# Scatters of the routed rows in another order, two at a time, and 24 of 64 moved into the routed stage

## What was changed

The 64 scatters are sent by choice instead of by token tile: the choice with the lowest expert (k = 3) of all 16 token tiles first, then k = 2, 1, 0. At most two are under way, where there were four. The first 40 are sent in the dispatch, the other 24 in the routed stage, by GpSimd, behind the load of the weights of expert 2 and ahead of the load of those of expert 3. A semaphore counts finished passes (one choice of all token tiles). A tile of expert e waits for min(e, 3) + 1 passes before it is turned: SyncE loads that number for each tile. The first two tiles are turned in the dispatch, after passes 1 and 2. `rows` now lives through the routed stage, and half of the buffer for raw weights lies in it.

```diff
-ABREAST = 4
+class Scatters:
+    ABREAST, EARLY = 2, 40
+
+    def __init__(self, nc, ctx, rows, index, slot_rows):
+        self.nc, self.rows, self.index, self.slot_rows = nc, rows, index, slot_rows
+        self.sends = [(t, k) for k in reversed(range(TOPK)) for t in range(NT)]
+        ...
+    def send(self, pool, first, count):
+        for m in range(first, count):
+            t, k = self.sends[m]
+            lane = self.sent[m % self.ABREAST]
+            if m >= self.ABREAST:
+                pool.wait_ge(lane, 16 * (m // self.ABREAST))
+            if m >= NT + self.ABREAST - 1 and m % NT == self.ABREAST - 1:
+                pool.sem_inc(self.passes, 1)
+            self.nc.gpsimd.indirect_dma_start(
+                out=self.slot_rows, out_offset=bass.IndirectOffsetOnAxis(ap=self.index[:, t, k:k + 1], axis=0),
+                in_=self.rows[:, t, :, :].rearrange("p h d -> p (h d)"), in_offset=None
+            ).then_inc(lane, 16)
+
+    def finish(self, pool):
+        for lane in self.sent:
+            pool.wait_ge(lane, 16 * len(self.sends) // self.ABREAST)
+        pool.sem_inc(self.passes, 1)
...
 # dispatch, SyncE
             for dram, pair, loaded in first_pairs:
                 sp.dma_start(pair, dram).then_inc(loaded, 16)
+            for s in range(2):
+                sp.wait_ge(scatters.passes, s + 1)
+                sp.dma_start_transpose(xt[:, s, :, :], slot_rows[s * P:(s + 1) * P, :]).then_inc(x_loaded[s], 16)
 # dispatch, GpSimd
             pool.wait_ge(milestones, ROUTED)
-            for m, (t, k) in enumerate(sends):
-                ... (64 scatters, four lanes)
-            for lane in sent:
-                pool.wait_ge(lane, 16 * len(sends) // ABREAST)
+            scatters.send(pool, 0, scatters.EARLY)
 # dispatch, VectorE
+            step(nc.vector.tensor_scalar(route["needs"][:, :], owner[:, :], float(TOPK - 1), 1.0, ALU.min, ALU.add))
 # routed stage
-        raw_w = sb("raw_w", [P, 2, WC], F32)
-        xt = sb("xt", [P, 2, 2 * DC, P], F16)
+        raw_w = [sb("raw_w", [P, WC], F32)[:, :],
+                 rows[:, :, :, :].rearrange("p t h d -> p (t h d)")[:, 0:2 * WC].bitcast(F32)]
 # routed stage, SyncE
-            for s in range(2):
-                turn_rows(s, s)
             n = turns(sp)
             with sp.Fori(0, n) as i:
                 for s in range(2):
                     sp.wait_ge(ab_done, 2 * i + s + 1)
                     sp.sem_inc(slot_free, 1)
+                    need = sp.value_load(route["needs"][0:1, bass.ds(2 * i + 2 + s, 1)], min_val=1, max_val=TOPK)
+                    sp.wait_ge(scatters.passes, need)
+                    sp.sem_inc(slot_free, 1)
                     turn_rows(s, 2 * i + 2 + s)
 # routed stage, GpSimd
             for share in range(LOADS):
                 load_raw(2, share)
+            scatters.send(pool, scatters.EARLY, len(scatters.sends))
+            scatters.finish(pool)
             pool.wait_ge(raw_loaded[0], 16 * LOADS)
             for share in range(LOADS):
                 load_raw(3, share)
             for e in range(2, E):
                 ... (wait for expert e - 2, cast, 16 subtracts, loads of expert e + 2)
```

More of the change, by code:

```diff
@@ L1454, in add, with route_and_share @@
                                      ALU.add).then_inc(self.added, 1)
-ABREAST = 4
-def route_and_share(nc, split, sems, ident, x_sb, moments, xn, rows, route, wg_dram, we_dram, slot_rows, first_pairs):
+class Scatters:
[3 more added lines that the diff above has]
+        self.sends = [(t, k) for k in reversed(range(TOPK)) for t in range(NT)]
+        self.sent = [ctx.enter_context(nc.semaphore(f"sc_sent{n}")) for n in range(self.ABREAST)]
+        self.passes = ctx.enter_context(nc.semaphore("sc_passes"))
+    def send(self, pool, first, count):
[14 more added lines that the diff above has]
+        pool.sem_inc(self.passes, 1)
+def route_and_share(nc, split, sems, ident, x_sb, moments, xn, rows, route, wg_dram, we_dram, slot_rows, scatters, first_pairs,
+                    xt, x_loaded):
     with ExitStack() as ctx:
@@ L1514, in route_and_share @@
         SHIFTED, CHOSEN, ROUTED = 1, 2, 3
-        sent = [sem(f"sent{n}") for n in range(ABREAST)]
         block = ctx.enter_context(nc.Block())
@@ L1534, in _ @@
                                     base=0, pattern=[[1, P]], channel_multiplier=-1).then_inc(made, 1)
-            sends = [(t, k) for t in range(NT) for k in range(TOPK)]
             for n in range(shared.by_pool):
@@ L1678, in _, with routed_experts @@
             shared.scalar(act)
-def routed_experts(nc, ident, route, we_dram, w, pairs_loaded, slot_rows, slot_outs, jobs):
+def routed_experts(nc, ident, route, we_dram, w, pairs_loaded, rows, xt, x_loaded, scatters, slot_rows, slot_outs, jobs):
     SHARES, LOADS = 16, 4
@@ L1705, in routed_experts @@
         jobs_loaded, jobs_done = sem("jobs_loaded"), sem("jobs_done")
-        x_loaded, y_stored = [sem("x_loaded0"), sem("x_loaded1")], [sem("y_stored0"), sem("y_stored1")]
+        y_stored = [sem("y_stored0"), sem("y_stored1")]
         a_done, ab_done, gate_ready, h_ready, slot_free = (
@@ L1737, in load_raw @@
                 at = slice(share * (WC // LOADS), (share + 1) * (WC // LOADS))
-                pool.dma_start(raw_w[:, e % 2, at], we_dram[e, :, at]).then_inc(raw_loaded[e % 2], 16)
+                pool.dma_start(raw_w[e % 2][:, at], we_dram[e, :, at]).then_inc(raw_loaded[e % 2], 16)
             for e in range(2):
@@ L1753, in _ @@
                 pool.wait_ge(raw_loaded[e % 2], 16 * LOADS * (e // 2))
-                nc.gpsimd.tensor_copy(w[:, e % 2, 0, :], raw_w[:, e % 2, :]).then_inc(w_high, 1)
+                nc.gpsimd.tensor_copy(w[:, e % 2, 0, :], raw_w[e % 2]).then_inc(w_high, 1)
                 pool.wait_ge(w_high, e - 1)
@@ L1757, in _ @@
                     at = slice(share * (WC // SHARES), (share + 1) * (WC // SHARES))
-                    nc.gpsimd.tensor_tensor(w[:, e % 2, 1, at], raw_w[:, e % 2, at], w[:, e % 2, 0, at], ALU.subtract
+                    nc.gpsimd.tensor_tensor(w[:, e % 2, 1, at], raw_w[e % 2][:, at], w[:, e % 2, 0, at], ALU.subtract
                                             ).then_inc(w_low, 1)
@@ L1993, in decoder_block @@
                 "pairs": sf("fx_pairs", [1, 1], I32),
+                "needs": sf("fx_needs", [1, TILES], I32),
             }
@@ L1996, in decoder_block @@
             pairs_loaded = [ffn.enter_context(nc.semaphore(f"pairs_loaded{k}")) for k in range(2)]
-            with nc.sbuf_tensor("fx_rows", [P, NT, 2, D], F16) as rows:
-                route_and_share(nc, split, sems, ident, x_sb, moments, xn, rows, route, a["wg"], a["we"], slot_rows,
-                                [(we_pairs[e], w[:, e, :, :], pairs_loaded[e]) for e in range(2)])
+            xt = sf("fx_xt", [P, 2, 2 * DC, P], F16)
+            x_loaded = [ffn.enter_context(nc.semaphore(f"x_loaded{k}")) for k in range(2)]
+            rows = sf("fx_rows", [P, NT, 2, D], F16)
+            scatters = Scatters(nc, ffn, rows, route["index"], slot_rows)
+            route_and_share(nc, split, sems, ident, x_sb, moments, xn, rows, route, a["wg"], a["we"], slot_rows, scatters,
+                            [(we_pairs[e], w[:, e, :, :], pairs_loaded[e]) for e in range(2)], xt, x_loaded)
             combine_and_share(nc, sems, x_sb, xn, route, a["we"], slot_outs, a["out"],
-                              lambda jobs: routed_experts(nc, ident, route, a["we"], w, pairs_loaded, slot_rows, slot_outs, jobs))
+                              lambda jobs: routed_experts(nc, ident, route, a["we"], w, pairs_loaded, rows, xt, x_loaded,
+                                                          scatters, slot_rows, slot_outs, jobs))
 def laid_out(inputs):
```

## The program it belongs to

```python
x = x + _L0_attn_ref(_layernorm(x), w_qkv, w_out)
x = x + _L0_xattn_ref(_layernorm(x), ctx_2048, ctx_2048, ...)
x = x + _L0_ffn_ref(_layernorm(x), Wg, W1, W3, W2, Ws1, Ws3, Ws2)

def _moe_forward(x, Wg, W1, W3, W2, Ws1, Ws3, Ws2):   # E = 16, TOPK = 4, G = 4, TOPK_G = 2
    scores = softmax(xt @ Wg.T)
    sg = scores.reshape(T, G, E // G)
    gidx = top_k(sg.max(axis=-1), TOPK_G)[1]          # two of four groups
    gmask = one_hot(gidx, G).sum(axis=1) > 0
    masked = where(gmask[:, :, None], sg, -inf).reshape(T, E)
    topi = top_k(masked, TOPK)[1]                     # four experts a token
    weights = take_along_axis(scores, topi, axis=1)
    combine = zeros((T, E)).at[arange(T)[:, None], topi].add(weights)
    h = silu(einsum('td,eid->eti', xt, W1)) * einsum('td,eid->eti', xt, W3)
    y = einsum('etd,te->td', einsum('eti,edi->etd', h, W2), combine)
    z = silu(xt @ Ws1.T) * (xt @ Ws3.T) @ Ws2.T
    return y + z
```

## Where the time went without the edit

| | |
|---|---|
| time, median of 3 | 1784.39 us |
| profiled execution's own time | 1797.91 us |
| its span | 1796.0 us |
| scatters issued by GpSimd | 1068.2 to 1150.2 us of the span |
| first transpose issued | 1205.0 us |
| last transpose issued | 1664.9 us |
| TensorE busy | 1473.7 us, 82% |
| VectorE, ScalarE, GpSimd busy | 58%, 35%, 39% |

### Its profile

One profiled execution on the slowest core, in us unless ns is written; L12 is line 12 of the kernel. 1 busy time (PEld: TensorE's weight loads), 2 busy tenths in 40 slices (PEclk: granted clock), 3 DMA queues, 4 the chain that ended last, 5 costly groups with the idle time before them and its releaser, 6 DMA issues. The chain is left out here.

```text
span 1796.0 us, 28480 instructions
## 1 busy us (share of the span) xinstructions
PE 1473.7 (82%) x9504; PEld 694.0 (39%) x9521; DVE 1036.9 (58%) x1787; ACT 620.4 (35%) x1107; POOL 692.5 (39%) x707
## 2 busy tenths in 40 slices
PE   4689999884688888888888594388999999999887
PEld 2355545440122222222222351145555555556433
DVE  6446465566687878877886562023454544534476
ACT  4242404141475665665757540111111111111111
POOL 1000001145743444444301237403655646646474
PEclk9899999885599999999999687599999999999999
DMA  5862537213811312311200135306664656653465
GB/s 210 247 185 87 155 116 229 87 49 70 238 43 37 71 30 42 71 31 30 60 1 1 51 133 202 140 12 178 174 185 136 173 148 174 169 162 87 126 193 174
DMA packets 197159, 211.25 MB, mean 118 GB/s; under 512 B 90000, under 2 KB 162256, under 8 KB 196688
## 3 DMA queue, kind: packets, MB, share of 16 engines
q1 hardware_dynamic: 167696, 123.67, 26.4%
q0 software_dynamic: 18592, 66.99, 12.0%
q10 hardware_dynamic: 10784, 19.47, 2.9%
HBM read 101.09 MB, written 88.87 MB: 106 GB/s over the span
## 5 line engine op out<-in xcount | busy, mean ns | idle before, releaser
L1035 DVE TENSOR_REDUCE ca_mx<-ca_sc 128x1 f32<-128x512 f32 x512 | 326.0, 678 | 114.1 <-PE ca_sc L947 113.7
L78 PE MATMUL re_ab<-fx_w,re_xt 128*128 x1800 | 297.8, 316 | 13.2 <-DMA re_xt<-slot_rows 12.4
L1177 ACT ACTIVATE ca_pt<-ca_st 128x512 f32<-128x512 f32 x512 | 264.6, 595 | 114.4 <-PE ca_st L959 114.3
L947 PE MATMUL ca_sc<-ca_ks,ca_qs 48*128 48x512 f16 x512 | 183.9, 412 | 43.5 <-DMA ca_ks<-ca_scratch 23.3
L78 PEld LDWEIGHTS re_ab<-fx_w,re_xt 128*128 128x128 f16 x1800 | 174.2, 99 | 112.4 <-issue 15.8
L959 PE MATMUL ca_st<-ca_qs,ca_ks 49*128 49x512 f16 x512 | 171.5, 393 | 50.3 <-ACT ca_pt L1177 41.8
L78 PE MATMUL sh_ab<-fx_xn,sh_pair 128*128 (+3 forms) x576 | 139.1, 398 | 61.2 <-issue 34.8
L78 PE MATMUL re_yp<-fx_w,re_ht 128*128 (+1 forms) x666 | 156.0, 379 | 0.0
L1758 POOL TENSOR_TENSOR fx_w<-re_raw_w,fx_w 128x272 f16<-128x272 f32 x224 | 153.9, 724 | 1.7
L972 PE MATMUL ca_pv<-ca_pt,ca_va 128*32 128x512 f32 x1024 | 143.1, 624 | 1.0 <-DVE ca_turned L1044 0.5
L959 PEld LDWEIGHTS ca_st<-ca_qs,ca_ks 49*128 49x128 f16 x512 | 42.2, 94 | 244.6 <-ACT ca_pt L1177 153.9
(11 more groups left out here) (241 smaller groups left out, 2350.8 us busy)
## 6 DMA issues: line engine op xcount, KB each, us to landing
re_raw_w<-in_we POOLq DMA_DIRECT2D x56, 544.0 KB, 4.6
slot_rows<-sa_zeros SPq DMA_DIRECT2D x12, 1792.0 KB, 15.9
slot_outs<-re_ys ACTq DMA_DIRECT2D x74, 256.0 KB, 2.0
sa_scratch<-home SPq DMA_DIRECT2D x16, 512.0 KB, 3.7
ca_scratch<-ca_qk SPq DMA_DIRECT2D x64, 128.0 KB, 1.8
sa_qs<-sa_scratch SPq DMA_DIRECT2D x12, 512.0 KB, 6.8
sa_ks<-sa_scratch SPq DMA_DIRECT2D x12, 512.0 KB, 6.7
ca_qs<-ca_scratch SPq DMA_DIRECT2D x48, 128.0 KB, 3.9
```

The source lines that it names most:

```text
L78: last = nc.tensor.matmul(out, lhs(a, c), rhs(b, c), start=(m == 0), stop=(m == total - 1), skip_group_check=parts > 1)
L947: nc.tensor.matmul(sc[:, m % RING, :], qs[rows, c % SLOTS, pair, qt * P:(qt + 1) * P], ks[rows, c % SLOTS, pair, :], start=True, stop=True ...
L1035: nc.vector.reduce_max(mx[:, qd // 4, qd % 4, 2 * a + jj:2 * a + jj + 1], sc[:, m % RING, :], AX.X).then_inc(maxed, 1)
L1177: nc.scalar.activation(pt[:, (4 * qd + k) % 8, :], st[:, m % RING, :], ACT.Exp, scale=SCALE).then_inc(exp_done, 1)
```

## On the chip

The kernel now needs 1.6% less time.

The changed kernel takes 1758.37 us, median of 4 runs (1751.66 to 1765.86). The kernel before, on the same chip, took 1784.47 us. The ratio is 0.9844, 95% interval 0.9815 to 0.9874: 26.1 us faster.

The account below looks back on a forecast made before the run. The prediction took the kernel to be bound, where the change acts, by what the scatters do to the engines beside them. It summed 31 us gained less 14 lost, about 17 us off 1784.4, to 1767 us, range 1744 to 1787.

Parts of the forecast that it names:

- The sum: Dispatch and routed stage together: 31 us gained less 14 us lost, about 17 us faster on 1784.4 us; faster given 0.80.
- The step that the stall lasts as long as the scatters of the dispatch: Dispatch: ScalarE stalls until the forty sends end near 1123, resumes near 1127.5, 27.5 us sooner.
- The other possibility, that two abreast starve ScalarE less: Dispatch: two scatters abreast may starve ScalarE less, ending the dispatch well before the sum; no size or own chance given.
- the first transposes, already landed: Start of the routed stage: the first transposes, having already landed, save about 4 us more.
- The pace with two abreast: Scatters of the dispatch: about 1.4 us a send instead of 1.27.
- The step that 11 to 15 us are lost at expert 2: Routed stage: expert 2's cast starts 47 to 51 us in, was 36.2; 11 to 15 us are lost.
- The scatters and their landing: GpSimd in the routed stage: 24 sends take 34 to 38 us, their landing 2.6 us.
- The 1 us put for a lower clock: Routed stage, after the wait at expert 2: 1 us added for a lower clock.
- The strongest way to slower: Routed stage: the 24 moved scatters stall TensorE and ScalarE as in the dispatch; about 1792 us, slower given 0.12.
- Its alternative: Routed stage: scatters crowd transposes and slow each other to over 2 us; expert 2 waits 30 us or more.
- the first term: Dispatch: the shorter stall and the landed transposes let the routed stage begin some 31 us earlier.
- the second: Routed stage: 14 us given back, from the loss at expert 2 and 1 us for a lower clock.

## Review

### Why the prediction was right in its direction and wrong in the size of its terms

The forecast was 1767 us, within 1744 to 1787, with 0.80 on faster. The kernel went from 1784.47 to 1758.37 us, ratio 0.9844 (0.9815 to 0.9874). The sum named the right two places, the stall beside the scatters and the weights of expert 2, but both terms were mis-sized, in opposite directions.

**The main cause.** The gain comes from sending the scatters less densely. Before, GpSimd issued one every 1.30 us. ScalarE got nothing done for 77 us, of which 12.7 us were an ordinary wait for TensorE's product. TensorE ran on for the first 23 us of scatters, then issued single matmuls 0.8 to 2.4 us apart, and at last waited 22.5 us for ScalarE. With two abreast and nothing else changed, the kernel took 1756.72 us, ratio 0.9828 (0.9791 to 0.9864), as fast as the whole change. With four abreast again in the changed kernel, it took 1784.24 us, ratio 0.9963, and ScalarE stalled for 47.8 us. No limit on the number under way is needed: with four allowed and GpSimd held to one send every 1.53 us by a small clear, the stall was gone too and the time was 1755.31 us. The limit of four had never been reached: a scatter's packets end 2.37 us after its issue begins, so before, too, more than two were under way for less than 1% of the time. The new order alone did nothing (ratio 1.0005).

**The step that the stall lasts as long as the scatters of the dispatch: wrong for two abreast.** The prediction shortened the stall to 40 sends and so had the routed stage begin some 31 us earlier. It vanished instead, and the first matmul came 65.4 us sooner after the first scatter (75.6 instead of 141.0 us). The 40th scatter was issued at 1130.9 us and the shared expert's last result at 1139.1 us: the scatters no longer set the end of the stage. The step does come out about right where the sends stay dense: with four abreast in the changed kernel the first matmul came 32.3 us sooner (108.7 us). So the error was to carry the stall over to the slower pace. The other possibility, that two abreast starve ScalarE less, was named in the prediction but stood outside the sum. Within that term, the first transposes, already landed, were to save about 4 us. They saved 1.7: from the shared expert's last addition to the first routed matmul it was 5.1 us before and 3.4 after.

**The pace with two abreast: put too short.** 1.4 us a send was expected. In the dispatch it was (1130.9 - 1066.9) / 39 = 1.64 us. It cost nothing there, since the shared expert ended later.

**The step that 11 to 15 us are lost at expert 2: right in mechanism, mis-sized.** The loss was 29.7 us: expert 2's first tile came 84.1 us into the routed stage instead of 54.4. The chain runs over GpSimd: 5.7 us until its load, 2.5 us to issue it, 55.0 us for 24 scatters and their landing, 3.1 us, then 17.9 us of cast and subtracts. The scatters and their landing were put at 37 to 41 us. What was missed is above all one wait of 13.59 us, for the landing of a scatter sent behind the 2.2 MB load on the same queue (q0 below), where the load's packets ended only at 1164.9 us. The same load held a transpose, on queue q1, and TensorE waited 14.31 us for it. A store of outputs, on q10, took 14.2 us to land, where the median is 2.1. The queues of this stretch in the changed kernel, 1148 to 1168 us (packets, MB, share of the 16 engines):

```profile
q1 hardware_dynamic: 1997, 0.50, 49.6%
q0 software_dynamic: 736, 2.75, 47.8%
q10 hardware_dynamic: 135, 0.25, 8.4%
```

Together they fill the DMA engines. By the Trainium skill, page "DMA: Bandwidth & Descriptors", section "Queues, rings and completion order", each DMA engine takes its queues in turn, a packet at a time. The trace agrees in so far as the first two queues have nearly half of the time each here. Sending the 24 scatters ahead of the load took the kernel to 1746.20 us (ratio 0.9752, interval 0.9715 to 0.9788), all but removed the wait on the transpose (0.5 us) and brought expert 2's tile to 71.8 us. The 1 us put for a lower clock behind that wait was about right: the rest of the hidden products took 1.0 us longer, and the first 12 matmuls of expert 2 3.70 us instead of 1.97.

**What the move of 24 scatters is worth.** With two abreast alone TensorE waits 38.1 us at the start of the routed stage for the scatters' tail. The change starts that stage 34.6 us sooner (75.6 against 110.2 us from the first scatter) and takes 35.6 us longer in it (491.9 against 456.3 us). As written, the move and the early transposes pay back all that they win. The changed kernel with all 64 scatters in the dispatch fits this: 1766.10 us, ratio 0.9864 (0.9825 to 0.9903), against which the move shows no clear gain either.

**The strongest way to slower.** It had the moved scatters stall the routed stage and gave about 1792 us. Its alternative, that transposes are crowded, a send takes over 2 us and expert 2 waits 30 us or more, nearly came about: the 24 sends took 55.0 us, 2.3 us each, and expert 2 came 29.7 us later, though by the load in front rather than by the scatters alone. It did not end in a slower kernel, because at this pace the engines were not stalled; with four abreast they were, and the time was near that of before (ratio 0.9963).

**How much was luck.** That the 17 us of the sum and the 26 us of the runs are near each other is luck: the first term was short by 34 us and the second by about 17 us. The two traces differ by 38.8 us and the medians by 26.1, as the traced execution of before was a slow one, so up to 12.7 us of these errors may be that execution's own.

### What to carry to other kernels

Where an engine beside a row of indirect DMAs idles with no producer in its program to wait for, try a slower pace of sends before moving or reordering them: here 0.2 to 0.3 us more between sends was worth 1.8% of the kernel. A gain at a stage's entry is easily lost when the engine that prepares the next buffers is given the moved work: follow its chain to the first wait. And try small transfers with a deadline ahead of a large load, not behind it: here that took the ratio from 0.9844 to 0.9752.

### What was not expected of the hardware

- Scatters of 128 rows of 2 KB, sent every 1.30 us, kept the DMA engines only 51% busy (193 GB/s) and still left ScalarE idle for 77 us, where it otherwise waits 12.7, and spaced TensorE's matmuls by up to 2.4 us; every 1.53 us, nothing of it was seen. The profile puts these waits down to "remote" and "issue". Which resource is short was not shown: fetch of instructions, the scatter descriptors or another path remain open.
- The effect has a sharp edge: 0.23 us more a send removed all of it, and the kernel became 1.8% faster with each scatter slower. No pace between the two was tried.
- A load of 2.2 MB ahead of the scatters made GpSimd wait 13.6 us for a landing, and held a transpose asked for 0.65 us behind its start so long that TensorE waited 9.6 us in one kernel and 14.3 us in another. Asked for 0.10 us ahead of the load, with two abreast alone, it cost 0.45 us.
